# Leaving out implied waits in the attention, shared and routed loops of a transformer kernel

**Trace summary.** How to read it: one execution, slowest core, us unless ns; L and a number is a source line. 1 busy time by engine, 2 the same in 40 slices (tenths; PEclk the granted TensorE clock), 3 DMA queues, 4 the chain that set the end, 5 groups by cost and what they waited for, 6 DMA issues and landing times. The chain is left out here.

```text
span 1918.9 us, 38996 instructions
## 1 busy us (share of the span) xinstructions
PE 1463.8 (76%) x9600; PEld 1132.9 (59%) x9601; DVE 1322.9 (69%) x3840; ACT 842.9 (44%) x2128; POOL 652.5 (34%) x855
## 2 busy tenths in 40 slices
PE   3979899998687694599999918787830399999910
PEld 3968333334577563499999904444620399999910
DVE  6854677775577674678778758866840677778757
ACT  2224566665123364366666601114620366666610
POOL 0000343343106674344444400001776444444410
PEclk9989999999888897799999959998965699999965
DMA  3028444441102357444444353102562544444457
GB/s 123 1 88 252 125 99 93 94 96 33 28 1 85 124 165 223 148 122 123 121 123 121 104 205 127 48 0 78 168 218 97 177 122 124 120 124 118 118 215 242
DMA packets 167367, 229.83 MB, mean 120 GB/s; under 512 B 66070, under 2 KB 124150, under 8 KB 166134
## 3 DMA queue, kind: packets, MB, share of 16 engines
q1 hardware_dynamic: 135718, 150.22, 28.5%
q0 software_dynamic: 26112, 73.44, 10.7%
q10 hardware_dynamic: 5456, 5.25, 0.8%
HBM read 134.42 MB, written 103.28 MB: 124 GB/s over the span
## 5 line engine op out<-in xcount | busy, mean ns | idle before, releaser
L1306 POOL DMA_INDIRECT y_rows<-moe_routed_place,work x288 | 275.7, 957 | 374.6 <-DVE moe_routed_place L1371 359.9
L915 POOL DMA_INDIRECT x_slots<-moe_early_rows,moe_slot_i x224 | 218.8, 977 | 388.9 <-DVE moe_slot_i L1003 315.7
L681 DVE TENSOR_SCALAR at_w<-at_s 128x1024 f32<-128x1024 f32 x144 | 174.8, 1222 | 65.3 <-PE at_s L700 64.7
L1403 PE MATMUL moe_routed_ps_h<-moe_w_hi,moe_routed_xT_hi 128*128 x576 | 213.1, 370 | 0.1
L1393 PE MATMUL moe_routed_ps_x<-ident,moe_late_rows 128*128 128x128 f32 x384 | 76.9, 282 | 163.8 <-DMA moe_late_rows<-x_slots 148.7
L651 ACT ACTIVATE at_w<-at_s,threshold 128x1024 f32<-128x1024 f32 x144 | 160.5, 1115 | 87.6 <-PE at_s L700 87.6
L1403 PE MATMUL moe_routed_ps_h<-moe_w_hi,moe_routed_xT_lo 128*128 x576 | 187.4, 325 | 0.0
L1403 PE MATMUL moe_routed_ps_h<-moe_w_lo,moe_routed_xT_hi 128*128 x576 | 187.3, 325 | 0.0
L1424 PE MATMUL moe_routed_ps_y<-moe_w_hi,moe_routed_hT_hi 112*128 x576 | 186.2, 323 | 1.2 <-DVE moe_routed_hT_hi L1364 1.2
L1358 DVE TENSOR_TENSOR moe_routed_hid_in<-moe_routed_first,moe_routed_ps_h 128x176 f32<-128x176 f32 x288 | 97.2, 337 | 95.6 <-ACT moe_routed_first L1326 82.8
L1326 ACT COPY moe_routed_first<-moe_routed_ps_h 128x176 f32<-128x176 f32 x288 | 88.0, 305 | 165.6 <-PE moe_routed_ps_h L1403 165.5
(11 more groups left out here) (277 smaller groups left out, 3502.8 us busy)
## 6 DMA issues: line engine op xcount, KB each, us to landing
moe_late_rows<-x_slots SPq DMA_DIRECT2D x192, 128.0 KB, 2.1
parts<-pr_parts SPq DMA_DIRECT2D x16, 1024.0 KB, 6.1
sm_sm_combine_rows<-y_rows SPq DMA_DIRECT2D x32, 512.0 KB, 5.3
combine_rows<-y_rows SPq DMA_DIRECT2D x32, 512.0 KB, 7.0
moe_routed_place<-x_slots SPq DMA_DIRECT2D x96, 128.0 KB
moe_w_lo<-in_w SPq DMA_DIRECT2D x64, 176.0 KB, 2.5
Q<-parts SPq DMA_DIRECT2D x96, 64.0 KB, 2.6
K<-parts SPq DMA_DIRECT2D x96, 64.0 KB, 3.3
```

The costliest lines, as they stand in the source:

```text
L681: evacuate(dve, it, k, 1, lambda out, s: nc.vector.tensor_scalar(out, s, -THRESHOLD, 0.0, ALU.add, ALU.max))
L915: self.nc.gpsimd.indirect_dma_start(out=self.x_slots[:, :], out_offset=bass.IndirectOffsetOnAxis(ap=self.slot_i[:, g, j, k:k + 1], axis=0) ...
L1306: nc.gpsimd.indirect_dma_start(out=y_dram[:, :], out_offset=bass.IndirectOffsetOnAxis(ap=dest[i % DESTS], axis=0), in_=y[i % Y_WAYS], in_o ...
L1403: last = nc.tensor.matmul(ps_h[q][:, 0:2 * HID], a[q][:, k, :], of_expert(w13[b], k, expert), start=(m == 0), stop=(m == len(terms) - 1))
```

**Starting point.**

| | before |
|---|---|
| median of three runs | 1918.7 us (1915.13 to 1920.97) |
| the profiled execution, its own time | 1921.13 us |
| the profiled execution, its span | 1918.9 us |
| instructions in the profile | 38996 |
| TensorE busy, share of the span | 1463.8 us, 76% |
| VectorE busy | 1322.9 us, 69% |
| ScalarE busy | 842.9 us, 44% |
| GpSimd busy | 652.5 us, 34% |

**Task.**

```python
# attention, per head of 16 features
w = where(causal, relu(q @ k.T * scale + 0.1), 0.0)
out = (w / (w.sum(-1, keepdims=True) + 1e-6)) @ v
# shared expert, then routed experts (four of sixteen for each token)
shared_out = (silu(x @ w1_shared) * (x @ w3_shared)) @ w2_shared
h3 = silu((x @ w1_routed[e]) * (x @ w3_routed[e]))
routed_out = sum over e of router_probs[e] * (h3 @ w2_routed[e])
```

**Modification.** Sixteen waits are taken out of the source and two are confined to the last steps; nearly all ran once per tile or unit. Each waited for something that a later wait of the same engine, or the order of another engine's work, already guarantees. In `weigh` the two waits for the weights remain only for the item that has no scores behind it, and in the shared stage the wait for `y_ready` remains only in the last step. No arithmetic, tile or transfer is changed.

```diff
@@ attend: evacuate (ScalarE and VectorE)
-            if some(units * it + k - W_BUFS + 1):
-                eng.wait_ge(pv_done, units * it + k - W_BUFS + 1)
             eng.wait_ge(s_made, pairs * units * it + n + 1)
@@ attend: weigh (TensorE)
-                def weigh(it, p, k):
+                def weigh(it, p, k, last_scores=False):
+
...
-                    for pr in range(pairs):
-                        pe.wait_ge(w_ready[pr], units * it + k + 1)
+                    if last_scores:
+                        for pr in range(pairs):
+                            pe.wait_ge(w_ready[pr], units * it + k + 1)
...
-                            weigh(it - 1, 1 - p, units - LAG + k)
+                            weigh(it - 1, 1 - p, units - LAG + k, not live(it, items))
@@ shared_and_dispatch: ScalarE, VectorE, TensorE
-                        if s >= 2:
-                            act.wait_ge(h_made, s - 1)
...
-                        if n >= 2:
-                            act.wait_ge(y_made, n - 1)
...
-                        if n >= 2:
-                            dve.wait_ge(h_turned, n - 1)
...
-                        if s >= 2:
-                            pe.wait_ge(xT_ready, s - 1)
...
-                        if n >= 2:
-                            pe.wait_ge(prod_ready, n - 1)
...
-                        if n >= 2:
-                            pe.wait_ge(hT_ready, n - 1)
...
-                        if n >= 2:
+                        if s >= TILES + 2:
                             pe.wait_ge(y_ready, n - 1)
@@ expert_tiles: ScalarE
-                        if some(i - 1):
-                            act.wait_ge(h_made, i - 1)
                         act.wait_ge(x_turned, i + 1)
...
-                        if some(i - 1):
-                            act.wait_ge(prod_ready, i - 1)
                         act.wait_ge(h_made, i)
...
-                        if some(i - 3):
-                            act.wait_ge(y_made, i - 3)
                         act.wait_ge(h_turned, i - 1)
...
                         act.wait_ge(prod_ready, i)
-                        if some(i - 2):
-                            act.wait_ge(h_turned, i - 2)
@@ expert_tiles: VectorE
                         dve.wait_ge(first_ready, n + 1)
-                        if some(n):
-                            dve.wait_ge(hid_ready, n)
@@ expert_tiles: TensorE
                         pe.wait_ge(rows_loaded[p % ROWS_AHEAD], 16 * (2 * u + p // ROWS_AHEAD + 1))
-                        if some(i - 1):
-                            pe.wait_ge(xT_lo_ready, i - 1)
...
                         pe.wait_ge(xT_lo_ready, n + 1)
-                        if some(n - 1):
-                            pe.wait_ge(prod_ready, n - 1)
...
                         pe.wait_ge(hid_ready, n + 1)
-                        if some(n - 1):
-                            pe.wait_ge(hT_lo_ready, n - 1)
...
                         pe.wait_ge(hT_lo_ready, n + 1)
-                        if some(n - 1):
-                            pe.wait_ge(y_ready, n - 1)
```

**Forecast.** The prediction took the routed loop to be bound by TensorE's stream, with time lost at 72 register-load steps. It took 0.13 us x 72 = 9 us from 1918.7, about 1910 us, range 1892 to 1921.

**Outcome.** The kernel now needs 1.2% less time.

The changed kernel takes 1894.2 us, the median of four runs (1892.8 to 1898.2), against 1918.2 us before (now the median of four runs, 1915.1 to 1921.0): a ratio of 0.9879, with a 95% interval of 0.9858 to 0.9899. The profiled execution took 1894.12 us.

A forecast was written before the change was run, and what follows sets the result against it.

The forecast's parts named there:

- The place: Routed loops: the gain comes at the 72 steps that load eight expert numbers into registers, each 0.56 us longer than others.
- attention and the shared stage: Both stages outside the routed loop: dropped waits there change next to nothing, 0 to 3 us for both.
- The size: Routed loops: a fifth to a third of the 0.56 us goes at each load step, 0.13 us x 72 = 9 us.
- with a register sum: Routed loop: each of two dropped TensorE waits, ahead of the transposes and ahead of L1403, takes a register sum along.
- While an engine idles for a later wait, a satisfied one ahead of it costs nothing: All engines: dropped waits return time only where the sequencer is late; ahead of a wait that holds, they return none.
- A somewhat longer lead built up in the three tiles before: Routed loop, three tiles before each load step: a longer TensorE lead gives part of the 0.13 us per step.
- Shorter instruction streams are fetched with other stalls at the loops' ends: Loops' ends: fetch stalls give back the gain and, as a guess, some 6 us more, 1925 us; chance of slower 0.07.

**Why the prediction named the right place and less than half of the gain.**

The forecast was 1910 us with a range of 1892 to 1921 us; the kernel takes 1894.2 us, 24.1 us less than before where 9 us were forecast.

**The main cause.** In the routed loops TensorE's sequencer, the part that works through the engine's instruction stream, loads eight expert numbers into registers in every fourth step, with one instruction of 0.56 to 0.92 us. Behind it the engine has run out of work: before, its weight loads stood idle for 0.40 us there on the tile shown below. Whatever the sequencer must do between that load and the next matmuls is then paid in full, and two of the dropped waits stood there. With these two put back into the changed kernel, in the 72 load steps alone, it took 1914.4 us instead of 1894.2 us, and the two loops 606.3 us instead of 590.8 us. With all four TensorE waits of that loop put back into the changed kernel, it took 1913.5 us, and the loops 607.6 us. The rest of the loops' gain, 6 to 7 us, came from ScalarE's waits, as shown further below. The records of the sequencer show the path on one tile, before and after (start us, duration ns; the first line is the register load; weight loads of the matmuls ahead of the transposes are left out):

```
before                                          after
1004.054  830  TENSOR_LOAD  expert numbers       992.274  903  TENSOR_LOAD  expert numbers
1004.943   51  EVENT_SEMAPHORE  xT_lo_ready
1005.019  138  LDWEIGHTS  transposes             993.226  140  LDWEIGHTS  transposes
1005.069   32  ALU_OP                            993.256   32  ALU_OP
1005.078  144  LDWEIGHTS  transposes             993.285  142  LDWEIGHTS  transposes
1005.161   51  EVENT_SEMAPHORE  prod_ready
1005.267   46  FUSED_REGOPS                      993.348   46  FUSED_REGOPS
1005.363  186  LDWEIGHTS  first weights          993.443  186  LDWEIGHTS  first weights
```

From the end of the load to the first weights it is 0.48 us before and 0.27 us after: two waits, 0.21 us. Each records 51 ns and costs about twice that: the next instruction starts 76 and 106 ns after the wait has started. In the 22 load steps that open a pass of the hardware loop, no separate wait stands there. The threshold is summed in a register behind the load and the wait rides on that sum; these steps take 0.47 us before and 0.33 us after over the same stretch (medians).

**The place: right.** The prediction put the gain into the 72 steps with a register load, said that the loop is bound by TensorE's stream, and gave attention and the shared stage 0 to 3 us. The loops gave 22.7 us of the 27.0 us between the two profiles, all of it in those steps (2.57 us became 2.27 us); the other three steps in four stand at 2.00 to 2.01 us with the waits and without them. Attention's output matmuls span 265.0 us before and 266.0 us after, and the two shared stages 90.8 and 105.6 us before, 90.7 and 105.5 us after, from the first transpose to the last matmul.

**The size: wrong, and this step failed.** A step with the load took 0.56 us longer than the others. The prediction let a fifth to a third of that go, 0.13 us x 72 = 9 us, since no row priced a wait. Measured is 22.7 us / 72 = 0.32 us. The two waits behind the load alone make 15.5 us / 72 = 0.22 us of it; the prediction had named both and put them too low. It also put each wait "with a register sum", which the trace shows behind the load in those 22 steps alone. The waits of ScalarE, which the prediction put at nothing, make 6 to 7 us of the 22.7 us. That the time still fell inside the stated range, near its lower end, is owed to the range's width. The price of TensorE's waits could have been read before: the views leave semaphore waits out, but the trace of before has them between the load and the first weights, as above.

**"While an engine idles for a later wait, a satisfied one ahead of it costs nothing": wrong on ScalarE.** Where two waits stand ahead of one instruction, one of them mostly becomes an instruction of its own here. In the pairs looked at here it was the one written last in the source, and ahead of one ScalarE copy that was the wait that really holds. Ahead of the copy of the first products (`h_made` tells that they are there), the separate wait was for `h_made`, and the copy itself carried the wait for `prod_ready`, which had long been met. So the copy could go out only after the separate wait had ended. The Trainium skill, "Perfetto Trace Analysis", section "Identifying Dependency Chains", says that an instruction that waits on several engines may get EventSemaphore instructions ahead of it; the trace agrees, with 1116 of them on ScalarE before and 151 after. The timeline before, and then after (another tile), from the last of the first matmuls to this copy and to VectorE's product, which waits for the copy:

```profile
1001.67 0.32 PE L1403 MATMUL moe_routed_ps_h<-moe_w_lo,moe_routed_xT_hi 128*128 x1
...
1002.09 0.30 ACT L1326 COPY moe_routed_first<-moe_routed_ps_h 128x176 f32<-128x176 f32 x1 [0.54 <-PE moe_routed_ps_h L1403]
...
1002.42 0.34 DVE L1358 TENSOR_TENSOR moe_routed_hid_in<-moe_routed_first,moe_routed_ps_h 128x176 f32<-128x176 f32 x1 [0.21 <-ACT moe_routed_first L1326]
```

```profile
1002.54 0.32 PE L1377 MATMUL moe_routed_ps_h<-moe_w_lo,moe_routed_xT_hi 128*128 x1
...
1002.90 0.31 ACT L1310 COPY moe_routed_first<-moe_routed_ps_h 128x176 f32<-128x176 f32 x1 [0.64 <-PE moe_routed_ps_h L1377]
...
1003.24 0.34 DVE L1336 TENSOR_TENSOR moe_routed_hid_in<-moe_routed_first,moe_routed_ps_h 128x176 f32<-128x176 f32 x1 [0.37 <-ACT moe_routed_first L1310]
```

From the last matmul's start to the copy's it is 0.42 us before and 0.36 us after; over the tiles, the copy starts 1.31 us after the first matmul before and 1.25 us after (medians). VectorE's low part of the hidden tile, which follows from it, starts 0.06 us earlier too. This reaches the end through the register load: TensorE's sequencer stops ahead of the second products until VectorE has delivered that part (in the kernel after, its register instruction starts 39 ns after VectorE's end at the median), and the load comes behind. The runs give this 6 to 7 us: the loops took 607.6 us with all of TensorE's waits back and the others gone, against 613.6 us before, and 597.7 us with TensorE's waits gone and the others kept, against 590.8 us after. That it runs through ScalarE's waits rather than VectorE's is read from the traces: VectorE's product, ahead of which the one wait stood that VectorE lost in this loop, starts 0.34 us after the copy before and after alike. There the quoted sentence holds. No run took the two engines' waits apart.

**"A somewhat longer lead built up in the three tiles before": right in kind, with a small share.** The load starts 0.65 us ahead of the last matmul that was issued before it, instead of 0.34 us (medians), but it also lasts longer, 0.81 instead of 0.65 us, so half of the lead is given back. In the 22 steps that open a pass of the loop it lasts 0.59 us in both, and nothing is given back. With two of TensorE's waits put back just ahead of the load, the loops took 595.4 us instead of 590.8 us; the earlier copy on ScalarE, above, works through this lead too.

**"Shorter instruction streams are fetched with other stalls at the loops' ends", the forecast's way to a slower kernel: not seen.** The other steps keep their time, and the load steps became shorter, those that open a pass of the loop too (2.74 us became 2.44 us).

**What to carry to other kernels.**

A wait that is always met is not always free: look for the points where an engine's sequencer is late (a load into registers, the top of a loop), list the waits between such a point and the next matmul, and price each by the time from its start to the next instruction's start in the trace, here about 0.1 us and not the 51 ns of its record, times its executions. Between two waits ahead of one instruction, the one that ends last should be the one the instruction itself carries; where one of the two is implied, leaving it out does that. Where TensorE has work queued, as in three of four steps here, the same waits cost nothing: 2.00 to 2.01 us with them and without.

**What the runs showed of the hardware that had not been expected.**

- A wait of TensorE's own records 51 ns, but behind the register load, where nothing was left to compute meanwhile, some 140 of them cost 15.5 us, 0.11 us each. The form made no difference: from the load's end to the first weights the two waits cost 0.21 us both where they were separate and where a register sum carried them (medians of the run with the two put back against the kernel after).
- The load of eight numbers into TensorE's registers took 0.56 to 0.92 us (5th to 95th percentile in the kernel after), and longer when it began while more matmuls were still to run: 0.81 us at the median with a lead of 0.65 us, 0.65 us with one of 0.34 us. The Trainium skill, "DMA: Bandwidth & Descriptors", section "Latency and other measured facts", gives a `tensor_load` a floor of about 600 ns; 70 of the 74 loads here agree, with 0.59 us or more, though four were shorter, the shortest 0.34 us.
- A separate wait for the data ahead of a ScalarE copy, with a record of 17 ns, delayed the copy by 0.06 us: it started 0.42 us after the start of the last matmul instead of 0.36 us.
